# Attention with top-32 selection: ScalarE's copies of the shift rows and of a head's outputs placed in the step that has no Sign pass, and the shift awaited at the score products

**Trace summary.** How to read it: one execution, slowest core, us unless ns; L and a number is a source line. 1 busy time by engine, 2 the same in 40 slices (tenths; PEclk the granted TensorE clock), 3 DMA queues, 4 the chain that set the end, 5 groups by cost and what they waited for, 6 DMA issues and landing times. The chain is left out here.

```text
span 3028.5 us, 68495 instructions
## 1 busy us (share of the span) xinstructions
PE 2553.2 (84%) x18828; PEld 1633.4 (54%) x18829; DVE 2583.6 (85%) x18341; ACT 1846.4 (61%) x2384; POOL 1740.9 (57%) x3807
## 2 busy tenths in 40 slices
PE   8948888888888888888888888824644999999998
PEld 5514444444444444444444444412544999999998
DVE  6869999999999999999999999768554777777774
ACT  2238898988988988989898898811221222222222
POOL 2028888888888888888888888600261111111212
PEclk9969999999999999999999999955767999999999
DMA  6851121121121211212112112011332222222221
GB/s 205 256 147 37 28 58 42 28 63 37 35 55 37 63 28 37 63 28 51 48 28 63 37 33 58 2 43 44 95 119 100 72 70 67 58 65 62 56 45 18
DMA packets 106572, 187.82 MB, mean 62 GB/s; under 512 B 26321, under 2 KB 68561, under 8 KB 103121
## 3 DMA queue, kind: packets, MB, share of 16 engines
q1 hardware_dynamic: 79952, 153.41, 18.6%
q0 software_dynamic: 17920, 29.52, 4.6%
q10 hardware_dynamic: 8320, 0.56, 0.2%
HBM read 123.87 MB, written 61.64 MB: 61 GB/s over the span
## 5 line engine op out<-in xcount | busy, mean ns | idle before, releaser
L657 DVE MAX8 a_cand<-a_sc 128x8 f32<-128x43 f32 (+1 forms) x12288 | 1568.0, 195 | 22.1 <-ACT a_sc L596 22.1
L596 ACT COPY a_sc<-a_ps_s 128x1024 f32<-128x1024 f32 x512 | 520.7, 1017 | 131.7 <-PE a_ps_s L497 129.0
L607 ACT ACTIVATE a_pT<-a_ps_e 128x1024 f32<-128x1024 f32 x512 | 521.5, 1019 | 88.4 <-PE a_ps_e L518 85.2
L514 PE MATMUL a_ps_e<-a_floor,a_onesb 128*128 128x384 bf16 x1024 | 337.2, 329 | 199.6 <-ACT a_pT L607 197.1
L1512 POOL DMA_INDIRECT out<-e_y,e_xin x80 | 124.1, 1551 | 609.0 <-ACT e_y L1637 578.9
L589 ACT ACTIVATE a_side<-a_sc,a_next_under 128x1024 bf16<-128x1024 f32 x384 | 445.6, 1160 | 2.7 <-POOL a_next_under L754 2.4
L516 PE MATMUL a_ps_e<-a_big,a_side 128*128 128x128 bf16 x4096 | 394.8, 219 | 0.0
L516 PEld LDWEIGHTS a_ps_e<-a_big,a_side 128*128 128x128 bf16 x4096 | 313.8, 97 | 145.0 <-issue 0.6
L518 PE MATMUL a_ps_e<-a_qs,a_ks 99*128 99x512 bf16 x1024 | 391.0, 382 | 0.0
L551 PE MATMUL a_ps_o<-a_pT,a_vs 128*32 128x512 f32 x2048 | 368.7, 602 | 1.1 <-ACT a_pT L607 1.1
L1569 PE MATMUL e_ps_gu<-e_xh,e_wl 128*128 128x256 f32 x1280 | 362.1, 283 | 5.2 <-DVE e_xl L1648 5.2
(11 more groups left out here) (223 smaller groups left out, 5240.3 us busy)
## 6 DMA issues: line engine op xcount, KB each, us to landing
a_mask<-in_mask SPq DMA_DIRECT2D x32, 512.0 KB, 6.0
a_ks<-scr_k SPq DMA_DIRECT2D x32, 384.0 KB, 4.5
a_qs<-scr_q SPq DMA_DIRECT2D x192, 64.0 KB, 5.2
scr_disp<-a_blank SPq DMA_DIRECT2D x16, 650.0 KB, 7.3
e_xin<-scr_disp SPq DMA_DIRECT2D x40, 260.0 KB, 2.8
a_vs<-scr_v SPq DMA_DIRECT2D x32, 272.0 KB, 5.3
p_ctxT<-in_ctxT POOLq DMA_DIRECT2D x8, 1024.0 KB, 9.4
a_ks<-scr_k SPq DMA_DIRECT2D x32, 256.0 KB, 5.4
```

Of the source, the lines that this page charges most:

```text
L514: nc.tensor.matmul(ps_e[:, i * S + OWN * P:(i + 1) * S], onesb[:], floor[:], start=True, stop=False)
L596: nc.scalar.copy(sc[:, T % SCORES, :], ps_s[:]).then_inc(copied, 1)
L607: nc.scalar.activation(pT[:, 2 * n:2 * n + 2, :].rearrange("p k q -> p (k q)"), ps_e[:], ACT.Exp).then_inc(expd, 1)
L657: ins = nc.vector.max(c[:, 8 + n:8 + n + 7 * CH + 1:CH], sc[:, T % SCORES, pl.cut[n]:pl.cut[n + 1]])
```

**Timings so far.**

- measured time, median of 3: 3032.92 us
- the profiled execution: its time, its span: 3030.43 us, 3028.5 us
- span from 900 to 1500 us (attention): VectorE busy: 594.28 us of 600
- same stretch: ScalarE, TensorE, GpSimd busy: 538.34, 530.68, 517.67 us
- same stretch: granted TensorE clock: 1.00
- 1000 to 1400 us: VectorE's idle time before MAX8 of a_sc (L657): 0.0 us
- first and last reciprocal of a head (L695), 128 in all: 249.6 us, 1972.5 us

**Task.**

```python
q = (layernorm(x) @ Wq.T + bq)      # heads: (8, 16, 512, 16)
k = (ctx_1024 @ Wk.T + bk)          # (8, 16, 1024, 16)
v = (ctx_1024 @ Wv.T + bv)
scores = einsum('bhqd,bhkd->bhqk', q, k) / sqrt(16)
vals, idx = top_k(scores, 32)
p = softmax(vals)
ctx = sum over the 32 picks of p * v[idx]
x = x + tanh(g_xattn) * (ctx @ Wo.T + bo)
x = x + tanh(g_ffn) * moe(layernorm(x))     # top-2 of 8 experts
```

**Change tried.**

`shift(H)` moves in ScalarE's program from step 4H+7 to step 4H+9 (ahead of that step's Exp), and `take_out(H)` from 4H+14 to 4H+13. `turn_out(H)` moves in TensorE's program from step 4H+15 to 4H+14. In `mark`, the wait for the shift no longer stands ahead of the floor and side products but ahead of the score products, and in all marks the two score products come after all floor and side products. The number of instructions of each kind stays.

```diff
             def mark(H, n):
 
                 u, j = H // HG % 2, H % HG
-                if n == 0:
-                    pe.wait_ge(shifted, H + 1)
                 if H or n:
                     pe.wait_ge(expd, PAIRS * H + n)
                 if n == 0:
...
                     for qt in range(QT):
                         nc.tensor.matmul(ps_e[:, i * S + qt * P:i * S + (qt + 1) * P], side[:, (QT * H + qt) % SIDES, keys],
                                          big[:], start=False, stop=False)
+                if n == 0:
+                    pe.wait_ge(shifted, H + 1)
+                for i in range(2):
+                    keys = slice((2 * n + i) * P, (2 * n + i + 1) * P)
                     mm = nc.tensor.matmul(ps_e[:, i * S:(i + 1) * S], ks[:, u, j, keys], qs[:, u, j, :],
                                           start=False, stop=True)
                 mm.then_inc(marked, 1)
...
-                H, n = head_at(s, 15)
+                H, n = head_at(s, 14)
                 if H is not None and n == 0:
                     turn_out(H)
...
-                H, n = head_at(s, 7)
+                H, n = head_at(s, FIRST)
                 if H is not None and n == 0:
                     shift(H)
-                H, n = head_at(s, FIRST)
                 if H is not None:
                     exp(H, n)
-                H, n = head_at(s, 14)
+                H, n = head_at(s, 13)
                 if H is not None and n == 0:
                     take_out(H)
```

**Forecast.** The prediction took the TensorE-ScalarE ring as the bound, VectorE just behind. Its terms, -0.9 + 0.55 + 0.4, summed to about 0 a head; keeping a small gain of 4 us gave 3029 us, range 3008 to 3050.

**Effect.** The edit cost 0.75% of the run time.

The changed kernel takes 3053.36 us (median; 3052.58 to 3059.82), the kernel before 3032.24 us in the same comparison: ratio 1.0075, 95% interval 1.0058 to 1.0093, so 21.1 us slower.

The account below looks back on a forecast made before the run.

Parts of the forecast that it names:

- the ring of TensorE and ScalarE: In attention, TensorE and ScalarE hand work to each other; claimed to hold a head at 13.7 us, VectorE 0.1 to 0.2 shorter.
- the late shift: In ScalarE's step without Sign, the shift begins only after the score copy; score products end about 0.55 us later a head.
- the gain of 4 us: Likeliest case for the whole kernel: a small part of the possible gain is kept, 4 us, giving 3029 us; faster 0.42.
- The turn leaves the long step: The 1.08 us turn of the outputs leaves TensorE's step that also holds a values product: about 0.9 us a head off.
- The passes pushed behind the output copy: ScalarE's mask pass and sum of counts delay the next copy by some 1.0 and 0.6 us, 0.4 averaged over four heads.
- The sum, -0.9 + 0.55 + 0.4: Round the TensorE-ScalarE ring: turn's gain, late shift and pushed passes together come to about 0 a head.
- VectorE limits a gain to 17 to 26 us: VectorE, close behind the ring in attention, limits any gain to 0.13 to 0.2 us x 128.
- The strongest way to the other side: Late shift and pushed passes cost 0.2 us a head more than the turn returns, 26 us: 3058 us; slower 0.27.

**Why the prediction was wrong.**

The forecast was 3029 us, between 3008 and 3050, with faster as the likeliest side. The kernel took 3053.36 us against 3032.24, ratio 1.0075 (1.0058 to 1.0093), slower by 21.1 us. The step that failed is the sum round the ring of TensorE and ScalarE: its term for the late shift was 0.55 us a head and measured 0.69, and the gain of 4 us had no term behind it.

**The main cause.** ScalarE's mask pass and its sum of counts, each once in four heads, were hidden before in ScalarE's idle time of 0.90 us ahead of a score copy. The change puts the output copy ahead of them, which waits 0.41 us for the values product, and so moves them into the way of the next score copy. A plain head fell from 13.68 to 13.47 us, but the head with the sum rose to 14.01 and the one with the mask pass to 14.51: four heads give back 0.84 us and pay 1.58. With both passes left out the new order took 2880.47 us and the old one 2886.14 (both runs also skip nearly all of the stage that does flagged tiles over again, 147 us, and are compared only with each other); so without them the change is not slower, and with them it is by 21 us. With the mask pass alone moved ahead of the Exp, where it fills ScalarE's waits of 0.70 us for the marks and 0.41 us for the values product, the changed kernel took 3030.14 us.

That needs the late shift as a partner: with the output copy and its turn moved but the shift left where it was, the passes stand in the same place, yet the kernel took 3022.43 us, against 3029.98 of the kernel before beside it. There a plain head needs only 13.19 us of TensorE and ScalarE, and the slack absorbs the passes. Either cure is enough to end the loss.

Point by point:

- *TensorE and ScalarE hold the pace in a ring, VectorE is close behind.* Right. In the steady part of the old kernel every reciprocal starts 0.04 us after the end of the turn of the outputs, and VectorE loses only some 0.13 us a head there.
- *The turn leaves the long step and gives back 0.9 us a head.* Right in size only for all that moved. Plain heads fell by 0.21 us although the late shift costs 0.69, which leaves 0.90. But with the output copy and its turn moved alone plain heads fell by 0.49 us, from 13.68 to 13.19. The rest came only where the shift left its old step as well, which was also the turn's: with the shift moved too, but put ahead of the copy, plain heads that waited for nobody else took 12.74 us, 0.94 less. The prediction gave the shift's leaving no term of its own. The turn was not tried alone.
- *The late shift costs 0.55 us a head.* The mechanism was right (the shift stands behind a copy, and the score products wait for it), the size too small: 0.69. With the shift alone moved the kernel took 3117.47 us, and every head 14.37 us instead of 13.68. The shift ends 1.51 us after the Exp before it (1201.52 to 1203.03), and from there to the next Exp it is another 0.69 (to 1203.72), 2.20 in all against 1.51; the prediction had the shift end after 1.42, and the products 0.55 later than before. That the copy ahead of the shift is to blame, and not the new order of the products, is shown by the shift put ahead of the copy: 3030.98 us, and the Exp after 1.53 us.
- *The passes pushed behind the output copy cost 1.0 and 0.6 us, 0.4 on the average of four heads.* Right: 1.04 and 0.54, 0.395.
- *The sum, -0.9 + 0.55 + 0.4, is about nothing, and the likeliest case keeps a gain of 4 us.* This is the step that failed. As written the terms give +0.05 us a head, 6 us slower, and no term paid for a gain; with the late shift at its measured 0.69 in place of 0.55 they give +0.185, times 128 is 24 us slower, against 21.1 measured.
- *VectorE limits a gain to 17 to 26 us.* Wrong too. The 0.13 to 0.2 us a head behind it hold for three heads of four, in which VectorE's own pace is 13.45 us. In the fourth it takes 14.1, waiting in part for GpSimd, which was to be seen in the old kernel's own first 450 us (reciprocals 13.45, 13.45, 13.44 and 14.12 us apart), where VectorE works off its backlog. The floor is 54.5 us in four heads against 54.74, a gain of 8 us at most; with the outputs' part alone it was 7.5. In the order of the change the fourth head takes 14.3, and four take 54.64 us without the passes and 54.68 with the mask pass ahead of the Exp, so by the steady part that order could gain about 3 us.
- *The strongest way to the other side: the late shift and the pushed passes cost 0.2 us a head more than the turn gives back, 3058 us.* That is what happened, in these terms and nearly in this size: 0.185 us a head, 3053.36 us.

A pass that waits for nothing itself could be pushed because ScalarE ran its instructions in the order of the program: behind the output copy the passes come only after its wait of 0.41 us, and the mask pass put ahead of the Exp ran at once, in ScalarE's wait. The Trainium skill, page "Perfetto Trace Analysis", section "Tensor Engine Instruction (MATMUL, LD_WEIGHTS)", says that the queues of ScalarE, VectorE and GpSimd are strictly first in, first out. The trace agrees with it in these rows.

**What to carry to other kernels.**

An idle stretch of an engine may already be in use by something that does not appear in the head you look at: before filling it, list what runs there once in four or sixteen rounds, and place an operation that must wait behind the ones that need not. When two engines hand work to and fro, sum the terms round the ring over the full period of the rare operations, and forecast no gain that has no term in it. The pace of the engine that comes next in line is read over the same full period, best in a stretch where it works off a backlog.

**What the runs showed of the hardware.**

The granted TensorE clock fell to half, its level of 1.2 GHz, for some 3 us in four places of the changed kernel's profiled execution (near 455, 568, 682 and 794 us), always in a head with the mask pass. Stretches of 3 us around the second (busy time of the five engines, clock, DMA share, GB/s):

```profile
561.00:564.00 3.00, 3.00 (x29) 1.27 (x21) 2.83 (x27) 2.59 (x5) 2.46 (x8) 1.00 0.29 63
564.00:567.00 3.00, 2.07 (x18) 1.15 (x13) 2.22 (x22) 3.00 (x4) 1.87 (x6) 0.98 1.08 206
567.00:570.00 3.00, 3.00 (x18) 1.56 (x20) 3.00 (x30) 2.40 (x3) 2.83 (x5) 0.50 0.99 150
570.00:573.00 3.00, 3.00 (x24) 1.19 (x17) 1.94 (x19) 1.55 (x3) 2.83 (x5) 0.95 0.73 245
```

TensorE had been idle for 0.93 us just before 566.76. These four heads took 16.1 us instead of 14.5, 6.4 us in all, which is what this execution took over the median. The other heads with the mask pass kept the full clock though ScalarE's order was the same in them and TensorE stood idle in the same place for 0.92 us, so what tips it is open. Between 300 and 1900 us only one other run shows such spells, the one with the shift ahead of the score copy: seven heads there, all with the sum of counts, took 16.0 or, once, 17.6 us, and VectorE's pace hardly changed (14.3 us once in place of 14.1). The Trainium skill, page "TensorE: Matmul & The Clock Gate", part 1, says that the clock is gated by how busy the array has lately been. The idle time ahead of the spell agrees with that, but as it stands in the unaffected heads too, it does not tell why these four.
